# In the convolution edge layer, ACT instead of DVE rounds the transposed sums to their high half

### What is the reference?

```python
def _L1_gnn_ref(h, weight, edge_weight, src, dst):
    hp = h @ weight                                   # weight 512 x 512
    msgs = hp[src] * edge_weight[:, None]             # 2500 edges, sorted by dst
    agg = jax.ops.segment_sum(msgs, dst, num_segments=h.shape[0])
    return jax.nn.relu(agg)
...
x = _layernorm(x + _L1_gnn_ref(x, L1_gnn_weight, edge_weight, src, dst), axis=-1)
...
```

### Which lines change?

ACT gets a function `round_sums`, which writes `t_hi` from `t_ps` with an activation (Copy) and holds the two waits that `split` had. In ACT's turn of tile s it stands ahead of `copy_sums(s+2)` and so behind `normalize(s-1)`. DVE's `split` keeps the subtraction.

```diff
@@ act @@
+                def round_sums(i, s):
+                    t = RING * i + s
+                    act.wait_ge(turned, t + 3)
+
+                    act.wait_ge(multiplied, t + 1)
+                    act.activation(t_hi[s % 2][:, :, :], t_ps[s % 2][:, :, :], ACT.Copy).then_inc(hi_done, 1)
+
                 copy_sums(0, 0)
+                round_sums(0, 0)
                 copy_sums(0, 1)
 
                 def body(i, last):
                     for s in range(RING):
+                        if s + 1 < RING:
+                            round_sums(i, s + 1)
+                        elif not last:
+                            round_sums(i + 1, 0)
                         if s + 2 < RING:
                             copy_sums(i, s + 2)
@@ dve @@
                 def split(i, s):
                     t = RING * i + s
                     q = s % 2
-                    dve.wait_ge(turned, t + 3)
-
-                    dve.wait_ge(multiplied, t + 1)
-                    dve.tensor_copy(t_hi[q][:, :, :], t_ps[q][:, :, :]).then_inc(hi_done, 1)
+
                     dve.wait_ge(hi_done, t + 1)
                     dve.tensor_tensor(t_lo[q][:, :, :], t_ps[q][:, :, :], t_hi[q][:, :, :].bitcast(F32),
                                       ALU.subtract).then_inc(lo_done, 1)
```

### What does the profiler show before the change?

The page is one execution under the profiler, slowest core; times in us unless marked ns, Lnnn a source line. Parts: engine busy times, 40 slices in busy tenths (PEclk is TensorE's granted clock), DMA queues, the critical chain, the costliest instruction groups (busy, mean ns, idle before and its releaser), DMA issues. The chain is left out here.

```text
span 2918.6 us, 35707 instructions
## 1 busy us (share of the span) xinstructions
PE 2525.4 (87%) x11306; PEld 1974.6 (68%) x11306; DVE 1581.0 (54%) x4824; ACT 1004.4 (34%) x1823; POOL 1026.9 (35%) x1007
## 2 busy tenths in 40 slices
PE   6968774977999986899799999999999959596597
PEld 5746562855877764688587788887888845364475
DVE  6736552743666422344154422488888858556475
ACT  5912110211244311122134432355544423355143
POOL 1063265024122335512422201156555545262232
PEclk9979886988999997999899999999999979898699
DMA  5334342532366421222246633356654436444421
GB/s 179 137 68 118 118 134 56 179 133 72 114 213 224 150 66 55 77 87 74 62 165 217 224 133 111 134 198 197 201 179 166 159 117 214 166 129 143 130 95 64
DMA packets 179492, 398.47 MB, mean 137 GB/s; under 512 B 52505, under 2 KB 81412, under 8 KB 178404
## 3 DMA queue, kind: packets, MB, share of 16 engines
q1 hardware_dynamic: 113792, 211.80, 21.2%
q0 software_dynamic: 65552, 184.85, 20.9%
HBM read 226.17 MB, written 170.41 MB: 136 GB/s over the span
## 5 line engine op out<-in xcount | busy, mean ns | idle before, releaser
L1434 PE MATMUL g_h_ps<-held_w_hi,g_x_hi 128*128 128x512 f32 x1264 | 532.1, 421 | 21.7 <-issue 18.8
L1435 PE MATMUL g_h_ps<-held_w_lo,g_x_hi 128*128 128x512 f32 x1264 | 501.2, 397 | 22.5 <-issue 22.4
L1436 PE MATMUL g_h_ps<-held_w_hi,g_x_lo 128*128 128x512 f32 x1264 | 501.7, 397 | 20.8 <-issue 20.4
L1469 ACT ACTIVATE g_act_t<-g_t_ps,g_b_col 128x256 f32<-128x256 f32 (+1 forms) x640 | 260.5, 469 | 420.5 <-PE g_t_ps L1408 347.9
L564 DVE CUSTOM_DVE_ANT_0 g_prod<-g_h_sb,g_a_rows 128x256 f32<-128x256 f32 x632 | 224.7, 421 | 226.7 <-ACT g_h_sb L462 154.8
L397 PE MATMUL g_h_ps<-g_w_hi,g_x_hi 128*128 128x512 f32 x616 | 251.4, 408 | 75.4 <-issue 53.5
L1553 DVE CAST g_x_hi<-g_act_t 128x512 fp32r<-128x512 f32 (+1 forms) x320 | 163.6, 511 | 252.3 <-ACT g_act_t L1469 225.9
L1434 PEld LDWEIGHTS g_h_ps<-held_w_hi,g_x_hi 128*128 128x128 f32 x1264 | 242.4, 192 | 83.1 <-issue 37.1
L1435 PEld LDWEIGHTS g_h_ps<-held_w_lo,g_x_hi 128*128 128x128 f32 x1264 | 242.4, 192 | 78.3 <-issue 35.4
L1436 PEld LDWEIGHTS g_h_ps<-held_w_hi,g_x_lo 128*128 128x128 f32 x1264 | 241.7, 191 | 75.7 <-issue 24.0
L1482 ACT ACTIVATE g_h_sb<-g_h_ps 128x512 f32<-128x512 f32 x158 | 94.5, 598 | 552.8 <-PE g_h_ps L1436 377.2
(11 more groups left out here) (402 smaller groups left out, 4464.8 us busy)
## 6 DMA issues: line engine op xcount, KB each, us to landing
h<-g_h_sb SPq DMA_DIRECT2D x158, 512.0 KB
g_x_in<-h SPq DMA_DIRECT2D x59, 512.0 KB
g_x_in<-in_dram SPq DMA_DIRECT2D x40, 512.0 KB
h<-g_rows SPq DMA_DIRECT2D x40, 512.0 KB, 3.3
x<-fc_x SPq DMA_DIRECT2D x20, 512.0 KB
x<-conv_x SPq DMA_DIRECT2D x20, 512.0 KB
x<-painn_normed SPq DMA_DIRECT2D x20, 512.0 KB
g_w_raw<-in_dram SPq DMA_DIRECT2D x12, 512.0 KB, 4.8
```

Of the source, the lines that this page charges most:

```text
L1434: pe.matmul(out, xh, wh, start=(k == 0), stop=False)
L1435: pe.matmul(out, xh, wl, start=False, stop=False)
L1436: last = pe.matmul(out, xl, wh, start=False, stop=(k == KC - 1))
L1469: last = act.activation(act_t[:, k, 0:width], t_ps[f % 2][:, c, 0:width], ACT.Relu, bias=b_col[:, m // GM, k:k + 1])
```

### What were the times without the change?

| | value |
|---|---|
| median of 3 runs | 2934.4 us (2924.37 to 2934.89) |
| profiled execution, its own time | 2920.36 us |
| its span in the profile | 2918.6 us |
| mean granted TensorE clock | 0.921 |
| PE, DVE, ACT, POOL busy | 87%, 54%, 34%, 35% of the span |
| `conv` products on PE, first and last start | 2409.9 and 2521.0 us |
| DVE L1974 (cast to `t_hi`), 20 times | 13.7 us busy, 686 ns each |
| DVE L1976 (subtraction to `t_lo`), 20 times | 13.8 us busy, 692 ns each |

### What was predicted before the run?

The prediction took a loop over DVE and ACT to bound the conv stage: 18 times 0.87 us is 15.7 us, less about 0.7 us at the first tile, so 2934.4 + 15 = 2949 us, range 2938 to 2957 us.

### Did it help?

Change in run time: +0.68%.

| | before | after |
|---|---|---|
| median of 10 runs | 2933.37 us (2923.53 to 2940.69) | 2951.9 us (2943.65 to 2956.93) |
| ratio, 95% interval | | 1.0068 (1.005 to 1.0085) |
| profiled execution, its own time / its span | 2920.36 / 2918.6 us | 2948.99 / 2946.9 us |
| conv stage, from its first table load to that of the painn stage | 2390.6 to 2536.0: 145.4 us | 2389.1 to 2552.7: 163.6 us |
| first z to second z | 8.08 us | 12.22 us |

The change costs about 20 us of 2933, by the ratio. The spans of the two profiled executions lie 28.3 us apart; 18.2 us of that are in the conv stage.

A forecast was written before the change was run, and what follows sets the result against it.

The forecast's parts named there:

- DVE sets the pace before, with 5.63 us per tile: Conv stage of the kernel before: DVE's instructions follow without a gap, 17 periods taking 95.76 us, 5.63 us each.
- a loop over both engines of 6.5 us takes its place: Conv stage, z to next z: through ACT's two normalizations and rounding, then DVE's subtraction, 6.5 us against 5.63 before.
- the extra time is 0.87 us in each of 18 periods, 15.7 us: Conv stage: the loop over DVE and ACT acts in 18 periods, each 0.87 us longer, 15.7 us in all.
- the first tile gains 0.7 us: Start of the conv stage: the first tile's rounding no longer queues behind DVE's split of the weights, about 0.7 us gained.
- the end of the stage is unchanged: End of the conv stage: the forecast has no term of its own for it, only the 18 periods and the first tile.
- the barrier hands all of it to the end: Behind the conv stage: the barrier passes the whole remaining 15 us on to the kernel's end, giving 2949 us.
- ACT might reach the rounding before DVE is through with y (2922 us): Conv stage: DVE stays the limit with 0.69 us less in each of 18 periods, about 2922 us; chance of faster 0.05.

### Why the prediction came out right, and which terms were off

The main cause is the place of the rounding in ACT's list. ACT runs its list in order, and the rounding of the next tile stands behind the two large normalizations of the tile before, so DVE, which paces this stage, waits 1.50 us in each period for a result whose input is ready 1.6 us before. With the rounding moved ahead of both activations the kernel took 2926.16 us instead of 2951.9, ratio to before 0.9988 (0.9968 to 1.0008); with it between them, 2937.18 us, ratio 1.0023 (1.0001 to 1.0044). With one activation of 0.7 us ahead of the rounding DVE waited 0.78 us in a period, with two 1.48.

- **That DVE sets the pace before, with 5.63 us per tile.** Right. A second trace of the kernel before gave 5.63 us again (95.74 us for 17 periods).
- **That a loop over both engines of 6.5 us takes its place.** Right: 6.49 us, with every leg within 0.05 us of the forecast. All legs had been read from rows of the kernel before; the rounding, priced by ACT's copy of the same shape with 0.05 us for the signal (0.65 us), took 0.60 us from its start to DVE's. DVE loses the cast (0.69 us), waits 1.50 us, and the sum over 17 periods is 110.39 - 95.77 = 14.6 us.
- **That the extra time is 0.87 us in each of 18 periods, 15.7 us.** The step that was mis-sized, low by about 3 us. 17 of the 18 periods grew by 0.86 us each on average, but not the first. Counted from the start of the stage, the second z came after 35.4 and 34.4 us with the change and after 32.3 and 31.1 us without it, so 3.1 and 3.3 us later in the two pairs of traces, where the forecast has 0.2 (one period's 0.87 less the 0.7 of the next point). At the entry of the loop ACT stands still ahead of the rounding of the third tile, 5.6 us in the first trace of the changed kernel and 4.3 in the second. Of the two traces of before, one has such a wait at the same tile (ACT lost 2.2 us and DVE 2.4), the other has none. The prediction read its periods from the third cast on, whose row shows the 2.40 us, and put a change in this wait at nothing without a reason. With ACT rounding it was longer in all four traces, also with the rounding ahead of both activations (5.0 us), so the place behind the activations doesn't explain it. Behind it PE, having done nothing for 6.5 us, ran at a granted clock of 0.50 (the 1.2 GHz level) from 2424 to 2428 us, and the next period took 6.78 us instead of 6.49 (7.30 in the second trace). What starts and ends this wait is open, and so is whether the change lengthens it: the evidence is four traces against two, and no run took it away.
- **That the first tile gains 0.7 us.** Right: from the start of the subtraction that gives the rest of the weights to the start of the first tile's own subtraction DVE took 2.21 and 2.20 us after, 2.93 and 2.92 before. From the stage's start to the first z it took 23.2 and 23.5 us after, 24.2 and 25.5 before; in the trace with 25.5 PE ran at a granted clock of 0.50 from 2411 to 2415 us, where the other three traces had 0.88 or more in the same part of the stage.
- **That the end of the stage is unchanged.** Off by 0.5 us: the last z came 4.59 us after the one before, against 4.10, since it now waits 0.4 us for the last product.
- **That the barrier hands all of it to the end.** It holds in sum: the conv stage grew by 18.2 us in one pair of traces and by 19.1 in the other, and the medians differ by 18.5. Single traces can't test it more closely, since the painn stage alone, with the same code, took from 174.0 to 184.5 us.
- **That ACT might reach the rounding before DVE is through with y (2922 us).** This didn't happen in this order, but it is what happened with the rounding ahead of both activations. The gain was smaller there than 0.69 us per period: 0.39 (5.24 against 5.63 us, in the sixteen periods behind the third z), since in about every second period DVE still waited for the rounding, which itself waited up to 0.99 us for PE's transposes.

The forecast was 2949 us, 15 us over before; measured were 2951.9 us, 18.5 over. The interval of the ratio, 1.005 to 1.0085, is 15 to 25 us, so the forecast lies at its lower end: the loop was forecast rightly, and the total came out low by the wait at the loop's entry.

The Trainium skill says on its page "TensorE: Matmul & The Clock Gate" (section "Architectural detail: the array is 16× 32×32, not 1× 128×128") that ACT and DVE work off their queues strictly first in, first out. The trace agrees: the rounding, ready at 2474.08 us, started at 2475.72, right behind the second activation. The Trainium skill's page "Perfetto Trace Analysis" (section "Optimizing Scalar/DVE Operations") says that where DVE is saturated, moving work to ScalarE may make sense. The traces here bear it out for the conv stage only in one of three places in ACT's list: 5.37 us per tile with the rounding ahead of both activations, 5.84 between them, 6.49 behind them, and 5.63 us with the rounding on DVE. The whole stage took 141.6 us with the rounding ahead of both activations, against 145.4 and 144.2 us with DVE rounding, but the time of the kernel doesn't show a gain (the interval of the ratio holds 1).

### What carries over to other kernels?

Before work is moved from a saturated engine to an idle one, find the slot it gets in the other's list, and add up the loop through both: what stands ahead of it there is paid in every period, however low that engine's busy share is (34% here). If the input is ready earlier than the slot, put the moved piece ahead of the long instructions that nobody on the path waits for; here that was worth some 23 us (ratios 1.0068 and 0.9988 to the kernel before). What such a move can bring is bounded by the next wait, here that of the rounding for PE's transposes: of 0.69 us taken from DVE's list, 0.39 us per tile came out.

### What did the runs show of the hardware?

- Rounding 128x512 from PSUM to fp32r took ACT 579 ns and DVE 686 ns. From the start of ACT's rounding to the start of DVE's instruction that waits for it, it was 0.60 us where the rounding took 0.57: the hand-over between the engines added 0.03 us.
- Large activations in a row (0.80 us each) start 0.71 to 0.72 us apart.
- After 6.5 us without a matmul PE came back at a granted clock of 0.50, and the matmuls of the next product took 0.63 us instead of 0.40. After 2.5 us of idle time at the same place, in the first trace of before, it came back at 1.00. The stretches of the kernel after, with their length, busy time (and count) of PE, PEld, DVE, ACT and POOL, then granted clock, DMA share and GB/s:

```profile
2416.00:2420.00 4.00, 1.98 (x4) 0.68 (x4) 0.68 (x3) 1.52 (x2) 3.09 (x4) 1.00 0.76 236
2420.00:2424.00 4.00, 0.00 (x0) 0.00 (x0) 0.09 (x1) 0.71 (x2) 1.07 (x2) 0.75 0.81 284
2424.00:2428.00 4.00, 3.34 (x8) 2.66 (x9) 3.51 (x11) 0.78 (x3) 0.00 (x0) 0.50 0.01 2
```

The same for the kernel before:

```profile
2420.00:2424.00 4.00, 1.53 (x6) 0.80 (x5) 2.37 (x4) 0.76 (x2) 2.38 (x3) 1.00 0.66 222
2424.00:2428.00 4.00, 3.60 (x17) 2.43 (x16) 3.45 (x14) 1.61 (x4) 0.38 (x1) 1.00 0.31 114
```
